# A gated delta-rule block with experts: key norms on 32-column tiles, products without a reader at both ends, and new order tables

## The diff under test

The norms of a chunk's keys are taken in four products of 32 weight columns each, with output on 32 partitions each. `keep_warm` issues products whose result nothing reads: 18 at the start of TensorE's program, once `rr` is set to one, and 9 around the turn of the second normed rows. Two of the four tiles with the `we3` weights lie in `sq_k` and `cacc[2]`, not in `km`, and are loaded ahead of the other two. All five order tables have new numbers, with entries of their own for heads 0, 1, 14 and 15; of them the diff below shows TensorE's first lines. In them head 0's key and value projections come before `decays_turned`.

```diff
 PE_SLOTS = {
-    "gate_rows": (-232,), "decays_turned": (-66,), "products_turned": (78,), "k": (49, 57), "v0": (65, 71),
...
-    "k@0": (-7, -1), "v0@0": (38, 92), "nk@0": (98,), "kk@0": (103, 107), "v1@0": (118, 119), "qz@0": (125,),
...
+    "gate_rows": (-659.5,), "decays_turned": (-486.5,), "products_turned": (-165,), "k": (54, 59.5),
...
+    "qs": (386,), "pu": (387.5,), "ot": (406.5,), "wo": (435.5,), "k@0": (-1068, -502.5), "v0@0": (-764.5, -394),
+    "nk@0": (-274,), "kk@0": (-177.5, -170.5), "v1@0": (-113.5, -85.5), "qz@0": (-32.5,), "kq@0": (6.5,),
...
@@ -350,7 +392,7 @@
         e_w3 = [t.rearrange("p (e k h) -> p e k h", k=KT, h=128) for t in (
-            flat(km)[:, 0:T], flat(km)[:, T:2 * T], xpad[2][:, 0:T], cacc[1][:, 0:T])]
+            flat(sq_k)[:, 0:T], cacc[2][:, 0:T], xpad[2][:, 0:T], cacc[1][:, 0:T])]
@@ -491,7 +533,11 @@
+            full["nk"].need(sp, NP - 1, 1)
+            sp.dma_start(e_w3[0], e3[:, 0:QE]).then_inc(flag("w_loaded_experts0"), 16)
             v_conv[1].need(sp, NP - 1, 1)
+            v_silu[1].need(sp, NP - 1, 1)
+            sp.dma_start(e_w3[1], e3[:, QE:2 * QE]).then_inc(flag("w_loaded_experts0"), 16)
             v_silu[0].need(sp, NP - 1, 1)
@@ -506,9 +552,6 @@
-            full["g"].need(sp, NP - 1, 4)
-            for i in range(2):
-                sp.dma_start(e_w3[i], e3[:, i * QE:(i + 1) * QE]).then_inc(flag("w_loaded_experts0"), 16)
@@ -519,6 +562,13 @@
         def _(pe):
 
+            def keep_warm(count, weights, columns):
+
+                for _ in range(count):
+                    PE.matmul(OB[:, 0:2 * C], weights, columns, start=True, stop=True)
+
+            pe.wait_ge(flag("warm_ready"), 1)
+            keep_warm(18, rr[:, 0, :], rr[:, :, :])
             pe.wait_ge(flag("wmod_loaded"), 64)
@@ -618,7 +668,8 @@
                     for c in range(NC):
-                        last = PE.matmul(b[:, c:c + 1], sq_k[:, c, :], ones, start=True, stop=True)
+                        for p in range(0, C, QB):
+                            last = PE.matmul(b[p:p + QB, c:c + 1], sq_k[:, c, p:p + QB], ones, start=True, stop=True)
@@ -788,10 +839,13 @@
+            acc_done.need(pe, NP - 1, 1)
+            keep_warm(7, ident, cst[:, C_ID:C_ID + 2 * C])
             pe.wait_ge(flag("rows_normed1"), 1)
...
             last.then_inc(flag("rows_turned1"), 1)
+            keep_warm(2, ident, cst[:, C_ID:C_ID + 2 * C])
@@ -1033,6 +1087,7 @@
+            V.memset(rr[:, :, :], 1.0).then_inc(flag("warm_ready"), 1)
             V.memset(half[:, 0, :], 0.5)
```

More of the change, by code:

```diff
@@ L54 @@
 PE_SLOTS = {
-    "gate_rows": (-232,), "decays_turned": (-66,), "products_turned": (78,), "k": (49, 57), "v0": (65, 71),
[15 rows of a table removed]
+    "gate_rows": (-659.5,), "decays_turned": (-486.5,), "products_turned": (-165,), "k": (54, 59.5),
[27 rows of a table added]
 }
 ACT_SLOTS = {
-    "exps": (-30,), "decay": (15,), "round": (32,), "k": (52, 59), "v0": (67, 84), "k_silu": (92,),
[14 rows of a table removed]
+    "exps": (-511,), "decay": (-200.5,), "round": (33.5,), "k": (51.5, 67.5), "v0": (73.5, 74), "k_silu": (93.5,),
[27 rows of a table added]
 }
 DVE_SLOTS = {
[L90 to L93, removed]
[11 rows of a table removed]
+    "gates": (-547.5,), "residual_gates": (-328.5,), "softplus": (-373, -362.5, -343.5), "beta": (-425,),
+    "products": (-269,), "tables": (3.5,), "k_conv": (73, 75.5, 77.5), "nk": (90.5, 93, 97),
+    "decays": (83.5, 86.5, 90, 99), "wl": (105,), "v0_conv": (86, 112, 118.5), "v1_conv": (134.5, 146, 151),
+    "q_conv": (140.5, 147, 149.5), "kq": (162,), "substitute": (150, 155, 168.5), "turn": (191.5, 197.5),
[23 rows of a table added]
 }
 POOL_SLOTS = {
-    "split": (156,), "triangle": (226, 235), "roots": (263,), "scale": (470,), "split@0": (111,),
-    "triangle@0": (182, 195), "roots@0": (273,), "scale@0": (465,), "split@15": (156,), "triangle@15": (185, 246),
-    "roots@15": (249,), "scale@15": (448,),
+    "split": (234.5,), "triangle": (284, 292), "roots": (357.5,), "scale": (559,), "split@0": (-902.5,),
[4 rows of a table added]
 }
 SP_SLOTS = {
-    "weights": (-34,), "decays": (56,), "gather": (105,), "blocks_in": (129,), "out_weights": (184,),
[4 rows of a table removed]
+    "weights": (-15.5,), "decays": (99.5,), "gather": (174,), "blocks_in": (174.5,), "out_weights": (441,),
[7 rows of a table added]
 }
```

## What the kernel has to compute

```python
h = _layernorm(x) * (1 + ca) + sa                 # modulation from silu(c) @ wmod
qkvz = h @ W_qkvz; ba = h @ W_ba                  # 16 key heads, 32 value heads
conv = silu(causal 4-tap convolution of q, k, v)
q = l2norm(q) * DK ** -0.5;  k = l2norm(k)        # l2norm: x * rsqrt(sum(x * x) + eps)
beta = sigmoid(b); alpha = exp(-exp(A_log) * softplus(a + dt_bias))
for each t:  S = S * a_t;  err = S^T k_t
             S = S + k_t (x) ((v_t - err) * b_t);  o_t = S^T q_t
og = rms_norm(o * silu(z)) * norm_weight
x = x + ga * (og @ W_out)
h = _layernorm(x) * (1 + cb) + sb
# router: softmax, top 4 of 16 experts; experts and 4 shared blocks
y = sum_e cw_e * ((silu(h @ we1_e) * (h @ we3_e)) @ we2_e), and the shared ones
x = x + gb * y
```

## The kernel as it stood

| | |
|---|---|
| time, median of 2 runs | 796.95 us (796.7 to 797.21) |
| time of the profiled execution | 797.4 us |
| its span, slowest of 8 cores | 795.5 us (782.8 to 795.5) |
| TensorE matmul busy | 700.6 us, 88% |
| VectorE busy | 649.0 us, 82% |
| ScalarE busy | 608.1 us, 76% |
| GpSimd busy | 175.2 us, 22% |
| chain that ended last | VectorE 33%, TensorE 32%, DMA 12%, issue 8%, SyncE's queue 7%, ScalarE 7% |

### Its profile

How to read it: one execution, slowest core, us unless ns; L and a number is a source line. 1 busy time by engine, 2 the same in 40 slices (tenths; PEclk the granted TensorE clock), 3 DMA queues, 4 the chain that set the end, 5 groups by cost and what they waited for, 6 DMA issues and landing times.

```text
span 795.5 us, 27294 instructions; the slowest of 8 cores (782.8 to 795.5 us)
## 1 busy us (share of the span) xinstructions
PE 700.6 (88%) x11270; PEld 619.5 (78%) x11270; DVE 649.0 (82%) x1700; ACT 608.1 (76%) x1531; POOL 175.2 (22%) x136
## 2 busy tenths in 40 slices
PE   4566788999999998999999999999999998989577
PEld 4545667888888887888889888888888888878477
DVE  5878776989998989989899989898989898754535
ACT  1345688998998898989899989898979998576031
POOL 1003131323232323131414141414132323100000
PEclk9877799999999999999999999999999999699879
DMA  7010314040403131313131313131313121013920
GB/s 224 8 67 14 107 29 122 17 120 17 121 16 121 17 110 28 107 30 105 30 106 34 106 32 101 29 108 28 110 27 96 39 73 23 15 29 78 257 72 7
DMA packets 112076, 55.26 MB, mean 69 GB/s; under 512 B 81712, under 2 KB 105648, under 8 KB 109904
## 3 DMA queue, kind: packets, MB, share of 16 engines
q1 hardware_dynamic: 111952, 53.51, 24.7%
HBM read 49.03 MB, written 4.46 MB: 67 GB/s over the span
## 4 chain that ended last, share of the span: by engine, by line
DVE 33%; PE 32%; DMA 12%; issue 8%; SPq 7%; ACT 7%; DVEq 0%; ACTq 0%
DVE cacc L1234 7%; DMA block_inverses<-xg 6%; PE bank L560 5%; DVE pg L1268 4%; DVE xg L1271 4%; SPq L455 4%; PE bank L754 4%; PE bank L570 3%; DMA xd<-block_inverses 3%; DVE rr L1308 3%; DVE st L1322 3%; PE bank L629 3%; PE bank L811 3%; PE bank L747 3%; ACT km L951 2%
## 5 line engine op out<-in xcount | busy, mean ns | idle before, releaser
L1234 DVE SCALAR_TENSOR_TENSOR cacc<-xpad,cw,cacc 128x1024 f32<-128x1024 f32 x96 | 130.9, 1365 | 3.0 <-ACT cacc L886 2.5
L1432 POOL TENSOR_TENSOR am<-am,lt 128x1024 f32<-128x1024 f32 x32 | 77.6, 2426 | 148.4 <-DVE lt L1109 86.6
L906 ACT ACTIVATE am<-bank,sj 128x128 f32<-128x128 f32 x256 | 71.2, 444 | 28.2 <-DVE sj L1216 14.1
L754 PE MATMUL bank<-st,kT 128*128 128x128 f32 x448 | 77.8, 297 | 16.1 <-DVE st L1322 11.6
L754 PEld LDWEIGHTS bank<-st,kT 128*128 128x128 f32 x448 | 63.2, 193 | 28.8 <-DVE st L1322 19.7
L1308 DVE SCALAR_TENSOR_TENSOR rr<-bank,tab,vp 128x128 f32<-128x128 f32 x224 | 67.5, 341 | 14.8 <-PE bank L754 14.5
L1109 DVE TENSOR_TENSOR_SCAN lt<-lt,cst 128x512 f32<-128x512 f32 x64 | 74.7, 1206 | 3.2 <-DMA lt<-decays 3.2
L885 ACT ACTIVATE xpad<-bank 128x512 f32<-128x512 f32 x96 | 60.2, 627 | 20.5 <-PE bank L560 18.7
L560 PE MATMUL bank<-h_hi,w_hi 128*128 128x512 f32 x192 | 71.5, 455 | 4.8 <-POOL w_lo L1424 3.2
L951 ACT ACTIVATE km<-bank,wl 128x128 f32<-128x128 f32 x224 | 62.6, 417 | 9.5 <-PE bank L671 9.4
L886 ACT ACTIVATE cacc<-bank,cw 128x512 f32<-128x512 f32 x96 | 68.6, 715 | 0.0
(11 more groups left out here) (218 smaller groups left out, 1692.5 us busy)
## 6 DMA issues: line engine op xcount, KB each, us to landing
lt<-decays SPq DMA_DIRECT2D x16, 1024.0 KB, 5.3
wq<-in_L_attn_W_qkvz SPq DMA_DIRECT2D x16, 768.0 KB, 7.5
wo<-in_L_attn_W_out SPq DMA_DIRECT2D x16, 256.0 KB, 2.9
diagonal_blocks<-am SPq DMA_DIRECT2D x128, 16.0 KB, 1.7
nt<-diagonal_blocks SPq DMA_DIRECT2D x16, 128.0 KB, 2.3
block_inverses<-xg SPq DMA_DIRECT2D x16, 128.0 KB, 4.4
xd<-block_inverses SPq DMA_DIRECT2D x128, 16.0 KB, 2.1
am<-in_L_ffn_we SPq DMA_DIRECT2D x2, 1024.0 KB, 11.6
```

The source lines that it names most:

```text
L754: PE.matmul(STEP[h][:, 0:C], keys[:, c, :], st[:, h, :], start=True, stop=True).then_inc(ks_full.sem, 1)
L906: last = A(am[n % 2][:, NC * h + c, :], b[:, C * i:C * (i + 1)], ACT.Copy, scale=sj[:, h, c:c + 1])
L1234: V.scalar_tensor_tensor(out=cacc[1 + h][:, :], in0=xpad[1 + h][:, j:j + T], scalar=taps[:, 2 + h, j:j + 1], in1=cacc[1 + h][:, :], op0=AL ...
L1432: P.tensor_tensor(own, own, decay, ALU.mult).then_inc(am_ready.sem, 1)
```

## A guess before measuring

The prediction took TensorE to limit the heads, closely followed by VectorE and ScalarE. From 797 us it took 10 for the norms, 9 at the start and 5 at the end: 773 us, 8 times in 10 within 759 to 786.

## On the chip

The kernel now needs 1.0% more time.

The changed kernel takes 805.54 us (median of 14 runs, 800.09 to 821.76) where the kernel before takes 797.21 (13 runs beside them): a ratio of 1.0104, 95% interval 1.0077 to 1.0131. It is 1% slower. The ratio leaves out executions in which one half of the chip ran slower than the other, as in the one of 821.76 us. The profiled execution is the one with a span of 803.3 us.

A forecast was written before the change was run, and what follows sets the result against it.

The forecast's parts named there:

- That TensorE limits the heads, so that shorter norms give 10 us: Between the ends: TensorE, busy 41.7 of 43 us, limits the heads; norms on four column tiles were counted as 10 us.
- the 17 that the shorter norms could free: Key norms: if tiles sharing rows overlap, up to 1.06 us saved a head, 17 us over 16 heads.
- The start, 9 us: Start: modulation and gate products at full clock, up to 7 us, plus head 0's earlier key projection; together 9 us.
- The start at 10.8 us in the kernel before, on which the forecast went: Start: readerless products were to fill TensorE's wait for weights until 10.79 us.
- The forecast's other part, that the key projection comes earlier: Start: head 0's key projection, at 44.51 us before, moves ahead of the turned decays; part of the 9 us.
- The end, 5 us: End: experts' weights leave the end of the queue and their first 24 instructions run at full clock; 5 us.
- The seven products whose result nothing reads held the turn of the normed rows: End: the seven products may hold that turn by a microsecond or two, allowed for in the 5 us.
- The way that was named to the other side: Norms: column tiles sharing rows take turns, 7 us a head instead of 1.8, total about 860 us; slower by over 2%: 0.05.

## Looking back

### Why the prediction was wrong

It said 773 us (759 to 786), with 0.74 for faster by over 2%; 805.5 us was measured, 1% slower.

**The main cause of the outcome.** The new order tables make VectorE's long value-tap steps (each adds one tap of the values' convolution over 128x1024 elements, with both inputs in SBUF) coincide with GpSimd's long products (triangles times decays, 2.4 us; low part of the weights, 1.8 us), and then one waits until the other has ended. In most heads two of these steps, 1.28 us each when alone, take 2.35 and 2.56 us and lie on the chain that ended last; VectorE is busy 677.0 us in place of 649.0. With the old tables put back and all else changed the ratio to the kernel before is 0.9989 in place of 1.0104. With the two GpSimd products cut to a few columns, which leaves the order and VectorE's work as they are, no step meets them, and the changed kernel goes from 1.0104 to 0.9724, some 30 us, while the kernel before goes to 0.9928, some 6 us. Not all of these 30 us are meetings: at heads 0, 1 and 15 GpSimd's products stand on the changed kernel's chain themselves, with 15.9 us, and get shorter by the cut. In the ten heads from 2 to 12 (from the start of one head's squared keys to that of the other's, medians of the eight cores), where only one such product of 2.90 us does, the changed kernel takes 418.6 us against 406.6 before, and with the cuts 402.3 against 402.5: there the whole loss of 12.0 us goes with the meetings.

**That TensorE limits the heads, so that shorter norms give 10 us: this step failed.** The norms got as short as forecast: 64 instructions on four column tiles in 0.70 us, not 1.80. With them alone in the kernel before the ratio is 1.0005 (0.9971 to 1.0038), so by that interval at most 2.3 us came of the 17 that the shorter norms could free, with TensorE busy 10.4 us less. The limit was inferred from 41.7 busy us of TensorE in a window of 43 us against 39 of two other engines. The window was not a head: heads followed each other every 40.7 us, and over 430 us TensorE was busy for 95%, VectorE and ScalarE for 90%. Busy shares that near each other don't name a limit. With the shorter norms TensorE waits 0.5 us a head for a copy by ScalarE, the weights of the first state step, and VectorE still waits 1.7 us a head for data from DRAM.

**The start, 9 us: this step was mis-sized.** On the slowest core it gave 1 us: ScalarE's squares of head 0's keys, which the norms read, start at 55.0 us where they started at 56.0. In the median of the eight cores they start at 52.9 in place of 56.4, 3.5 us earlier. The readerless products ran from 1.18 to 10.6 us on the slowest core, the modulation weights landed at 13.7 us, TensorE stood still for 3.08 us, and the 32 modulation products took 6.46 us, nearly the 6.99 of before, at a mean granted clock of 0.55, most of it at the lower level (1.00 is the full 2.4 GHz, 0.50 the lower 1.2). (The trace of the kernel before records 1.00 for its 6.99 us; that they ran at the lower clock was inferred from 0.22 us for each product.) The start at 10.8 us in the kernel before, on which the forecast went, was early: on six of the eight cores it came at 12.6 to 14.2. On the three cores of the changed kernel where TensorE stood still for 1.3 us or not at all, the 32 products took 3.6 to 3.7 us. The gate products, right behind, did get shorter, 4.2 for 6.9 us. The forecast's other part, that the key projection comes earlier, happened (33.4 us in place of 44.2), yet that wasn't where the first head waited: the first triangle product needs the decays, which pass through DRAM and landed at 59.5 us, and it began at 64.2 us against 64.8 (medians 60.7 and 65.6).

**The end, 5 us: the mechanism held, the size was 3.4 us.** From the last key-state product (745.75 us before, 756.86 after) to the end of the span it takes 46.4 us in place of 49.8; in the median of the cores, 46.4 in place of 48.6. The experts' first products wait for no weights any more, and they start at the full clock: the first 24 instructions take 2.9 us at a granted clock of 1.00, in place of 5.5 at 0.50. The seven products whose result nothing reads held the turn of the normed rows by 1.8 us, as was forecast: that turn came 6.26 us after the output products before, and 8.1 after. TensorE's timeline of the changed kernel:

```profile
761.31 1.58 PE L835 MATMUL bank<-wo,ogt 128*128 128x256 f32 x4 [0.83 <-ACT ogt L1065]
763.99 5.59 PE L568 MATMUL bank<-cst 128*128 128x256 f32 x14 [1.10 <-DVE acc L1403]
769.41 0.38 PE L846 MATMUL bank<-cst,o 128*128 128x128 f32 x2
...
771.15 0.69 PE L865 MATMUL bank<-rr,xpad 128*128 128x128 f32 x4
```

**What was left out.** The five tables, most of the diff, had no term in the sum but their first lines. They cost 1.15% by the run with the old ones. The way that was named to the other side, that column tiles take turns, didn't come about: they overlap.

**What stays open.** Without any meetings the changed kernel is 2% faster than the kernel before with the same cuts, all of it in the first two heads, the last head and the ends; how much of that is the norms, the readerless products or the order wasn't tried. At heads 0, 1 and 15 the meetings aren't told from the shortening of GpSimd's own products. Nor is it shown which wait took the second half of the norms' 1.1 us a head. An attempt to schedule the meetings away by moving two value-tap steps made the changed kernel slower (820.0 us): a product of 128x16 elements met a triangle product in their place, and the last decay scan came later.

### What to carry to other kernels

When a change reorders engines, lay VectorE's and GpSimd's timelines side by side and compare the mean of each long VectorE group before and after: a group whose shape and count are the same and whose mean has risen is waiting inside its busy time, and no list of waits shows it. An order tuned without that wait can look tighter and be slower; a test that moves one instruction moves the meeting elsewhere, so shorten the other engine's work instead, and all of it, and compare a stretch in which nobody waits for that work itself. And where three engines are busy for nine tenths of the period, don't count a saving on one of them as time. A first or last product read from one core can be that core's luck: look at all eight.

### What the runs showed of the hardware that wasn't expected

- The wait is for the whole instruction and doesn't depend on size: a VectorE product of 128x16 elements took 1.74 us in place of 0.17 because a triangle product was running on GpSimd until 439.49 us; the small one ended at 439.54.
- It goes both ways: GpSimd's 2.38 us product took 3.10 when it came while VectorE's step was running.
- Products of 128-row, 32-column weights with one moving column follow each other every 11 ns when they go round the four column tiles (0.70 us for 64), against 112 ns for 128 columns (1.80 for 16). The Trainium skill (TensorEngine Tiling (Array Packing), "Key Properties") says that tiles load weights and multiply independently; the trace agrees.
- What the useful products cost behind the readerless ones went with the gap between them. At the end there was no gap, and the experts' first 24 instructions ran at a granted clock of 1.00. At the start there was a gap of 0 to 3.08 us until the modulation weights landed, another on each core: with 1.32 us or less, on three cores, the 32 modulation products took 3.6 to 3.7 us; with 1.97 to 3.08 us, on five, they took 4.75 to 6.46. Two of the cores:

```profile
13.19 3.73 PE L578 MATMUL bank<-sm,am 128*128 128x1 f32 x32 [1.32 <-DMA am<-in_L_wmod]
...
13.71 6.46 PE L578 MATMUL bank<-sm,am 128*128 128x1 f32 x32 [3.08 <-DMA am<-in_L_wmod]
```
